# Per-pixel kernel weights spread over channels by row-group matmuls, and products of up to three taps in one vector instruction

### What is the reference?

```python
# layer 0: a 3x3 kernel of its own for every pixel and each of 16 channel groups
t = relu(batchnorm(einsum('bchw,oc->bohw', gn(x), w1)))          # 256 -> 64 channels
weight = einsum('bchw,oc->bohw', t, w2) + b2                       # 64 -> 9 taps x 16 groups
patches = stack([pad(gn(x))[:, :, i:i+H, j:j+W] for i in 3 for j in 3])
x = x + (weight * patches).sum(over the 9 taps)                    # x: (16, 256, 56, 56) float32
# layer 1: an ordinary 3x3 convolution with binary weights
bin_w = mean(abs(w)) * sign(w)                                     # 256 x 256 x 3 x 3
x = x + conv3x3(gn(x), bin_w, padding=1)
```

### What does the change do?

Rows of a block are stored with one border column between them: a block is 8 rows of 57, or 456 elements, and a shift by a tap is a plain offset into one run of elements. All matmuls of a block run over 456 columns; the convolution's used 440 or 448, and left out the border rows. The nine spreading matmuls, each with 96 rows of weights in and a wait of its own, become three groups of three. In a group each matmul reads its own 32 rows and writes a bank of its own. A group waits until VectorE has used all three banks of the group before; the first group of a block waits for the last term of the block before (`last_ready`). VectorE multiplies three taps, then two and the middle one, then two and the last one; there are eight product slots. `low_rows(g, 1)` moves to the end of the block before, and `low_rows(g, 2)` comes right after the first products. The convolution's low half is no longer stored with a scale of its own, so both halves use one copy of the sign weights, and `split` goes through one PSUM bank, one channel tile at a time. GpSimd adds the taps in a slightly other order.

```diff
+WP = W + 1
+WIDE = ROWS * WP
+FLAT = HP * WP + 4
...
         X = sb("X", [P, 2, KT, PIX])
-        X1 = sb("X1", [P, 2, KT, PIX])
-        XN = sb("XN", [P, KT, HP, HP])
-        HL = sb("HL", [P, 2, HP, KT, HP], F16)
-        PROD = sb("PROD", [P, RING, KT, BLK])
-        T = sb("T", [P, 2, BLK], F16)
-        WH = sb("WH", [TPT * WROWS, 2, BLK], F16)
-        WZ = sb("WZ", [TPT * WROWS, 2, WT, BLK], F16)
-        CW = sb("CW", [P, 2, KT, TAPS, KT * P], F16)
+        X1 = sb("X1", [P, 2, KT, NB * WIDE])
+        XN = sb("XN", [P, KT, FLAT])
+        HL = sb("HL", [P, 2, KT, FLAT], F16)
+        PROD = sb("PROD", [P, TAPS - 1, KT, WIDE])
+        T = sb("T", [P, 2, WIDE], F16)
+        WH = sb("WH", [TPT * WROWS, 2, WIDE], F16)
+        WZ = sb("WZ", [TPT * WROWS, 2, WT, WIDE], F16)
+        CW = sb("CW", [P, KT, TAPS, KT * P], F16)
...
-        HID, WTILE, BCAST, SCR, CONV = 0, 1, 2, 4, 6
-        STAT = slice(BLK, BLK + 2)
+        HID, WTILE, BCAST, UP, CONV = 0, 1, 2, 5, 6
+        STAT = slice(WIDE, WIDE + 2)
...
+        PRODUCED = (3, 3, 3, 5, 6, 5, 8, 8, 9)
+
+        ADD_ORDER = (0, 1, 2, 3, 5, 4, 6, 7)
...
+        def tap_of(j, k):
+            di, dj = divmod(k, 3)
+            start = WP * (ROWS * j + di) + dj
+            return slice(start, start + WIDE)
...
+                    for i, k in enumerate(ADD_ORDER[1:], 1):
+                        if i > 1:
+                            pool.wait_ge(added, g * SUMS + i)
                         if k < SUMS - 1:
-                            pool.wait_ge(prod_done, g * TAPS + k + 1)
+                            pool.wait_ge(prod_done, g * TAPS + PRODUCED[k])
                         else:
                             pool.wait_ge(last_ready, g + 1)
-                        pool.tensor_tensor(acc, PROD[:, 0, :, :] if k == 1 else acc, PROD[:, k % RING, :, :], ALU.add
-                                           ).then_inc(added, 2 if k == 1 else 1)
+                        pool.tensor_tensor(acc, PROD[:, 0, :, :] if i == 1 else acc, PROD[:, k, :, :], ALU.add
...
+            def split(n, parity, b, t):
+
+                if b == 0 and t == 0:
                     act.wait_ge(chain[1], (n + 1) * STEPS)
                 g = n * NB + b
-                if later(g):
-                    act.wait_ge(low_ready, g)
-                act.wait_ge(last_ready, slot)
-                last_reader = (n - 1) * NB + min(b + 1, NB - 1) + 1
-                if later(last_reader):
-                    act.wait_ge(conv_done, last_reader * KT)
-                src = X1[:, parity, :, cols_of(b)]
-                act.activation(PS[:, SCR:SCR + KT, 0:BLK], src, ACT.Identity, bias=NORM_UP[:, 1, parity, 1:2],
-                               scale=NORM_UP[:, 1, parity, 0:1])
-                act.activation(HL[:, 0, rows_of(b), :, 1:1 + W].rearrange("p r t c -> p t r c"),
-                               src.rearrange("p t (r c) -> p t r c", c=W), ACT.Identity,
-                               bias=NORM[:, 1, parity, 1:2], scale=NORM[:, 1, parity, 0:1]).then_inc(split_ready, 1)
...
+            def shifted(j, k, count=1, step=1):
+
+                one = XN[:, :, tap_of(j, k)]
+                return bass.AP(one.tensor, one.offset, [list(one.ap[0]), [step, count], list(one.ap[1]), list(one.ap[2])])
+
+            def weights(k, count=1, step=1):
+
+                banks = slice(BCAST + k % TPT, BCAST + k % TPT + step * (count - 1) + 1, step)
+                return PS[:, banks, 0:WIDE].unsqueeze(2).to_broadcast([P, count, KT, WIDE])
+
+            def products(g, parity, j, row):
+
+                dve.wait_ge(bcast_done, g * WT + row + 1)
+                slots_free(g, row)
+                if row == 0:
+                    dve.tensor_tensor(PROD[:, 0:3, :, :], weights(0, 3), shifted(j, 0, 3), ALU.mult).then_inc(prod_done, 3)
+                elif row == 1:
+                    dve.tensor_tensor(PROD[:, 3:6:2, :, :], weights(3, 2, 2), shifted(j, 3, 2, 2), ALU.mult
+                                      ).then_inc(prod_done, 2)
+                    dve.scalar_tensor_tensor(out=PROD[:, 4, :, :], in0=weights(4)[:, 0, :, :], scalar=BACK[:, parity, 0:1],
+                                             in1=XN[:, :, tap_of(j, 4)], op0=ALU.add, op1=ALU.mult).then_inc(prod_done, 1)
                 else:
-                    dst = PROD[:, k % RING, :, :]
-                dst = dst.rearrange("p t (r c) -> p t r c", c=W)
-                if k == TAPS // 2:
-
-                    for t in range(KT):
-                        ins = dve.scalar_tensor_tensor(out=dst[:, t], in0=weights, scalar=BACK[:, parity, 0:1],
-                                                       in1=shifted[:, t], op0=ALU.add, op1=ALU.mult)
-                else:
-                    both = weights.rearrange("p (t r) c -> p t r c", t=1).to_broadcast([P, KT, ROWS, W])
-                    ins = dve.tensor_tensor(dst, both, shifted, ALU.mult)
-                ins.then_inc(prod_done, 1)
+                    dve.tensor_tensor(PROD[:, 6:8, :, :], weights(6, 2), shifted(j, 6, 2), ALU.mult).then_inc(prod_done, 2)
+
+            def last_product(g, j):
+
+                if not early(g):
+                    dve.wait_ge(prod_done, g * TAPS + SUMS)
+                elif g > 0:
+                    dve.wait_ge(added, g * SUMS)
+                dve.tensor_tensor(LAST if early(g) else LAST_TAP, weights(8)[:, 0, :, :], XN[:, :, tap_of(j, 8)], ALU.mult
+                                  ).then_inc(prod_done, 1)
...
+            def low_half(n, b, t):
+
+                if t == 0:
+                    dve.wait_ge(split_ready, n * NB + b + 1)
+                dve.wait_ge(up_ready, (n * NB + b) * KT + t + 1)
+                dve.tensor_tensor(pixels_of_one(HL[:, 1, t, inner(b)]), pixels_of_one(PS[:, UP, 0:WIDE]),
+                                  pixels_of_one(HL[:, 0, t, inner(b)]), ALU.subtract).then_inc(low_ready, 1)
...
+                    g, buf_here = n * NB + j, (parity + j) % 2
+                    if im.here:
+                        dve.wait_ge(xn_ready, n * NB + min(j + 1, NB - 1) + 1)
+                        products(g, parity, j, 0)
+                    if isinstance(n, int) and (n, j) == (1, 0):
+                        channel_scales()
+                    if j == 1 and im.before:
+                        scale_and_bias(1, n - 1, 1 - parity)
+                    if im.here:
+                        low_rows(g, 2, buf_here)
+                    if last_conv_block(im, j):
+                        residual(*last_conv_block(im, j), 1)
+                    if nxt:
+                        low_activations(next_g, buf)
+                    if j == 4 and im.after:
+                        channel_stats(0, n + 1)
+
+                    if im.here:
+                        products(g, parity, j, 1)
+                    if nxt:
+                        low_rows(next_g, 0, buf)
+                    if conv_block(im, j):
+                        residual(*conv_block(im, j), 0)
+                    if j >= 1 and im.before:
+                        low_half(n - 1, j if j > 1 else 0, 0)
+                    if j == 1 and im.before:
+                        low_half(n - 1, 0, 1)
+                    if j == 0 and im.before:
+                        channel_stats(1, n - 1)
+
+                    if im.here:
+                        products(g, parity, j, 2)
+                    if j >= 1 and im.before:
+                        low_half(n - 1, j, 0 if j == 1 else 1)
+                    if im.here:
+                        last_product(g, j)
+                        if not early(g):
+                            final_term(g, parity, PROD[:, SUMS - 1, :, :], LAST_TAP)
+                    if j == 4 and im.after:
+                        group_variance(0, n + 1)
+                    if nxt:
+                        low_rows(next_g, 1, buf)
+                    if j == 1 and im.before:
+                        low_half(n - 1, 1, 1)
+                    if j == 0 and im.before:
+                        group_variance(1, n - 1)
+                    if im.here and early(g):
+                        dve.wait_ge(tensor_added, (g + 1) * len(TENSOR_TAPS))
+                        final_term(g, parity, LAST, EARLY_SUM)
+                    if j == 4 and im.after:
+                        scale_and_bias(0, n + 1, 1 - parity)
...
-            def broadcast(g, buf, k):
-
-                if k % TPT == 0:
-                    pe.wait_ge(z_ready, g * WT + k // TPT + 1)
-                last_use = g * TAPS + k - 1
-                if later(last_use):
-                    pe.wait_ge(prod_done, last_use)
-                pe.matmul(PS[:, BCAST + (buf + k) % 2, 0:BLK], SEL[:, k % TPT, :], WZ[:, buf, k // TPT, :],
-                          start=True, stop=True).then_inc(bcast_done, 1)
-
-
-
-            MIDDLE = TAPS // 2
-            tile_order = [(t, k, h) for t in range(KT) for k in range(TAPS) if k != MIDDLE for h in range(2)]
```

(151 more changed lines are left out.)

119 lines of the change are left out of this document (36 added, 83 removed).

### Where does the old version spend its time?

One profiled execution on the slowest core, in us unless ns is written; L12 is line 12 of the kernel. 1 busy time (PEld: TensorE's weight loads), 2 busy tenths in 40 slices (PEclk: granted clock), 3 DMA queues, 4 the chain that ended last, 5 costly groups with the idle time before them and its releaser, 6 DMA issues.

```text
span 2252.0 us, 33586 instructions
## 1 busy us (share of the span) xinstructions
PE 2152.1 (96%) x10404; PEld 1078.3 (48%) x10404; DVE 1896.9 (84%) x2578; ACT 1191.4 (53%) x1893; POOL 1609.4 (71%) x770
## 2 busy tenths in 40 slices
PE   5779999999999999999999999999999999999999
PEld 2335454544545454554545445454554545455544
DVE  7998898988889898888999888988888989888621
ACT  6665464654636455463645546465564646545320
POOL 4667787877878777787877778787787878778600
PEclk9999999999999999999999999999999999999999
DMA  4100202011020200101020020202002020000010
GB/s 165 57 1 17 82 26 82 25 53 56 25 83 26 82 27 24 76 33 76 26 82 26 25 84 26 82 25 82 27 25 83 26 82 25 25 26 25 28 39 33
DMA packets 36915, 108.15 MB, mean 48 GB/s; under 512 B 2944, under 2 KB 32224, under 8 KB 32736
## 3 DMA queue, kind: packets, MB, share of 16 engines
q1 hardware_dynamic: 36704, 105.62, 12.3%
HBM read 54.23 MB, written 51.38 MB: 47 GB/s over the span
## 4 chain that ended last, share of the span: by engine, by line
PE 80%; DVE 11%; POOL 4%; issue 3%; DMA 0%; SPq 0%; ACT 0%; DVEq 0%; POOLq 0%; ACTq 0%
PE PS L781 61%; PE PS L756 7%; PE PS L734 6%; PE PS L745 5%; DVE PROD L579 4%; POOL X L337 3%; DVE TMP L530 1%; DVE WZ L598 1%; DVE MSQ L519 1%; DVE PS L579 1%; POOL X L294 1%; DVE X L579 0%; DVE HL L605 0%; DVE X L613 0%; DMA X<-identity_dram 0%
## 5 line engine op out<-in xcount | busy, mean ns | idle before, releaser
L781 PE MATMUL PS<-HL,CW 128*128 128x440 f16 (+2 forms) x8064 | 1727.0, 357 | 2.9 <-DVE X L585 2.9
L337 POOL TENSOR_TENSOR X<-X,PROD 128x896 f32<-128x896 f32 x618 | 1292.1, 2091 | 212.2 <-DVE PROD L585 120.3
L781 PEld LDWEIGHTS PS<-HL,CW 128*128 128x128 f16 x8064 | 781.9, 97 | 811.6 <-issue 45.8
L579 DVE TENSOR_TENSOR PROD<-PS,XN 128x896 f32<-128x896 f32 x784 | 849.6, 1085 | 167.9 <-PE PS L756 143.2
L407 ACT ACTIVATE WH<-PS,B,MASK 96x448 f16<-96x448 f32 x336 | 241.5, 719 | 619.2 <-PE PS L745 618.9
L350 ACT ACTIVATE JUNK_X<-X 128x784 f16<-128x784 f32 (+1 forms) x464 | 411.0, 889 | 10.7 <-POOL X L337 10.7
L337 POOL TENSOR_TENSOR X<-PROD 128x896 f32<-128x896 f32 x103 | 220.0, 2136 | 231.8 <-DVE PROD L579 231.8
L756 PE MATMUL PS<-WZ,SEL 96*128 96x448 f16 x1008 | 359.2, 356 | 7.7 <-DVE PROD L579 2.9
L745 PE MATMUL PS<-T,W 128*96 128x448 f16 x672 | 187.3, 361 | 66.1 <-DVE WZ L598 63.7
L598 DVE SCALAR_TENSOR_TENSOR WZ<-PS,B,WH 96x448 f16<-96x448 f32 x336 | 225.8, 672 | 7.9 <-ACT WH L407 7.9
L613 DVE SCALAR_TENSOR_TENSOR X<-PS,CSC,X 128x448 f32<-128x448 f32 x224 | 150.9, 674 | 96.3 <-PE PS L781 96.3
(11 more groups left out here) (64 smaller groups left out, 769.4 us busy)
## 6 DMA issues: line engine op xcount, KB each, us to landing
out_dram<-X SPq DMA_DIRECT2D x112, 448.0 KB, 2.9
X<-x_dram SPq DMA_DIRECT2D x30, 1568.0 KB, 9.8
X<-x_dram SPq DMA_DIRECT2D x4, 784.0 KB, 6.6
X<-conv_w_dram SPq DMA_DIRECT2D x1, 2304.0 KB, 11.6
W2F<-w2t_dram SPq DMA_DIRECT2D x1, 144.0 KB, 7.5
W<-w1t_dram SPq DMA_DIRECT2D x1, 128.0 KB, 7.9
SEL<-sel_dram SPq DMA_DIRECT2D x1, 72.0 KB, 6.9
GAVG<-group_avg_dram SPq DMA_DIRECT2D x1, 64.0 KB, 8.2
```

Source lines behind the costliest of these rows:

```text
L337: pool.tensor_tensor(acc, PROD[:, 0, :, :] if k == 1 else acc, PROD[:, k % RING, :, :], ALU.add).then_inc(added, 2 if k == 1 else 1)
L579: ins = dve.tensor_tensor(dst, both, shifted, ALU.mult)
L781: ins = pe.matmul(grid(PS[:, CONV + o, 0:BLK])[:, r0:r1, c0:c1], CW[:, h, t, k, P * o:P * (o + 1)], HL[:, h, ROWS * b + di + r0:ROWS * b + ...
```

### What were the times without the change?

| | |
|---|---|
| median of 3 runs | 2252.59 us (2251.87 to 2254.38) |
| profiled execution's own time, and its span | 2253.83 us, 2252.0 us |
| PE (TensorE matmul) busy | 2152.1 us, 96% |
| DVE (VectorE) busy | 1896.9 us, 84% |
| POOL (GpSimd) busy | 1609.4 us, 71% |
| ACT (ScalarE) busy | 1191.4 us, 53% |
| granted TensorE clock, share of full speed | 0.989 |

### Did it help?

Run time went up by 6.7%.

The changed kernel takes 2405.51 us (median of 4 runs, 2404.71 to 2407.91) against 2253.27 us before: ratio 1.0675, 95% interval 1.0662 to 1.0689, slower by 152 us. The profiled execution spans 2403.0 us.

What follows compares the result with a forecast made beforehand. TensorE's fixed program was taken to bound the time; with the new chain, an image takes 7 x 17.8 + 7 = 132 us, 2 us less, so 15.5 images give -31 us: 2225 us, range 2150 to 2280.

Steps and rivals of the forecast that it cites:

- TensorE's own program gets shorter: TensorE, each block: spreading falls from 1.8 to about 0.6 us, convolution stays within 3%, leaving about 17.5 us a block.
- The new wait makes a loop that takes the gain back: First spreading group waits for the previous block's last term; the chain through weight tile 2 and VectorE takes 17.6 us.
- forecast 2 us of idle time: VectorE, each block: idles about 2 us after the first products, before `low_rows(g, 2)`.
- The statistics add 6 to 8 us an image: VectorE: statistics that it can't put into its idle time after the first products add 6 to 8 us an image.
- 15.5 images: Whole run: 2 us less an image, over 15.5 images, gives -31 us.
- Early blocks "up to 5 us": The nine early blocks, bound by VectorE, get the same kind of chain and cost up to 5 us.
- The strongest way to the other side: A group's spreading matmuls don't overlap, or ScalarE delays weight tiles: 0.4 us or more a block, 2275 us; slower 0.31.

### Why was the prediction wrong?

The forecast was 2225 us (2150 to 2280), faster; measured were 2405.5, against 2253.3 before. The forecast was a sum by images: seven blocks of 17.8 us and 7 us for the statistics, 132 us an image, and up to 5 us more for the nine early blocks. Measured are seven times 18.46 us and 14.0 us, 143.2 us an image, and 14.4 us for the early blocks. An ordinary block here is one without statistics (blocks 3 and 6, counted from 0); the last term is VectorE's last addition in a block.

*TensorE's own program gets shorter: right.* Forecast was 18.6 to about 17.5 us a block by spreading three taps at once; measured 17.87. A convolution matmul over 456 contiguous columns takes 194 ns where one over 440 or 448 strided columns took 197, and a group of three spreading matmuls 0.30 us where three single ones took 0.58 to 0.60. The forecast left out about 0.1 us in front of each group (eight convolution matmuls occupy 1.64 us there, 1.55 elsewhere).

*The new wait makes a loop that takes the gain back: right in kind, too small.* The first spreading group of a block waits for the last term of the block before. From there the forecast followed the work through weight tile 2 and VectorE back to the last term, and got 17.6 us, at most 17.8. Measured on this path are 18.06 us: 5.5 until ScalarE takes the tile, 0.8 on ScalarE, 11.6 on VectorE and 0.14 back to TensorE. But a second path, through tile 0 of the next block, which TensorE makes 10.4 us behind the first group, is 0.40 us longer, and it sets the 18.46 us. Moving tile 2 alone left the ordinary block 6 at 18.46 us, moving tile 0 too brought blocks 3 to 6 to 17.9 to 18.3. With all 96 weight rows read again by every spreading matmul, TensorE's own program was about 69 us longer over the run, and the kernel only 21 us slower. The forecast 2 us of idle time on VectorE behind the first products are 0.87.

*"The statistics add 6 to 8 us an image": this step failed most.* Seven ordinary blocks are 129.2 us, an image takes 143.2, so 14.0 us, twice the forecast. Of these 11.0 lie in blocks 1 and 2, which went from 35.2 to 47.9 us together. In block 1 the loop also holds VectorE's chain of small instructions for the scale and bias of the second norm (4.9 us, 2.0 before the change), one more low half of the convolution's input, and a 2.8 us wait for the high half (`split`), which ScalarE runs behind four partial sums. Before, spreading was double-buffered tap by tap and TensorE could run ahead: a late block 1 was made up in block 2 (16.3 us). In the changed kernel TensorE stands 5.3 us until the last term and then starts block 2 at half its clock.

The two terms together make 11.6 us an image, or about 171 us in the 14.7 images behind the early blocks, of the 180 us between forecast and measurement: 7.0 an image by the statistics, 4.6 by the ordinary loop. Two inputs of the sum were off as well, by little: an image took 133.1 us before the change as a mean, where the forecast had read 134.0 from one stretch, and it counted 15.5 images.

*Early blocks "up to 5 us":* 14.4 us. With weight tiles 2 and 0 made one group of 8 matmuls earlier, and the split put ahead of the partial sums in block 1, 9.1 of them were gone.

*The strongest way to the other side* named spreading matmuls that don't overlap, or ScalarE's pieces delaying weight tiles, at 0.4 us a block, 2275 us. The matmuls do overlap (0.30 us for three). ScalarE's sums did delay the work, but in one block of seven, at 2.8 us, and what they held up was the split and not a weight tile.

The main cause of the measured outcome is therefore the new order of waits, and for the most part no added work: three alterations of order (the split ahead of the partial sums in block 1, weight tiles 2 and 0 one group of matmuls earlier), with every instruction of the changed kernel kept, gave back 127 of the 152 us (2405.5 to 2278.7), 50 of them by the order of the split and the four sums in one block of seven. That VectorE's statistics lie in the loop was shown by shortening them: 31.6 us for 14.7 images. A part of the loss goes through TensorE's clock, which falls behind the waits. The mean granted clock went from 0.989 to 0.969; as it knows two levels, full and half, that is some 50 us at half before and 150 after. By this estimate the clock accounts for at most 50 of the 152 us; no run separates it from the waits that precede it. What holds the last 26 us over the kernel before is only narrowed down: blocks 1 and 2 still take 23.8 and 20.4 us, 18.8 and 16.3 before. A buffer that would let TensorE spread before the last term was not tried, nor were the three alterations on the kernel before.

### What carries over to other kernels?

When a change merges several small hand-overs into one large one, or makes a double buffer single, draw the loop of waits that it closes and walk it for every kind of block, the one with the extra work above all; the busy shares (all lower here) say nothing of it. If a loop has several paths, the last wait in front of its end names the longest one: here 0.40 us for tile 0, which the trace of the changed kernel showed, while the larger wait of 0.87 us for tile 2 stood earlier and set nothing. Moving a shorter path shows nothing, and can make the longer one longer (block 3 went from 18.46 to 19.19 us). The order in an engine with spare time (ScalarE at 51%) can still cost 2% of the whole (50 us).

### What did the runs show of the hardware?

Small VectorE instructions can take as long as one of GpSimd. The changed kernel's timeline of both engines, in block 1:

```profile
1017.76 2.17 DVE L555 SCALAR_TENSOR_TENSOR TMP<-RS,VAR 128x1 f32<-128x1 f32 x1
1019.96 0.15 DVE L557 TENSOR_SCALAR MSQ<-TMP 128x1 f32<-128x1 f32 x1
1020.15 1.97 DVE L558 TENSOR_TENSOR NORM<-RS,MSQ 128x1 f32<-128x1 f32 x1
```

```profile
1017.80 2.11 POOL L362 TENSOR_TENSOR X<-PROD 128x912 f32<-128x912 f32 x1 [3.73 <-DVE PROD L595]
1019.99 2.11 POOL L362 TENSOR_TENSOR X<-X,PROD 128x912 f32<-128x912 f32 x1
```

The instructions on one element per partition that read two tensors in SBUF end just after GpSimd's addition ends (1019.93 against 1019.91, 1022.12 against 1022.10), the one with a single tensor takes 0.15 us. The Trainium skill, "SBUF — State Buffer", "Who interferes with whom", has the rule: a VectorE instruction with two SBUF inputs contends with a GpSimd instruction that reads SBUF, and the port pair that they share is an exclusive lock. The trace agrees: both wait out a whole addition of 2.11 us. For the second norm the change made it dearer: three products become ready at once, GpSimd adds without a gap, and two instructions of the chain behind them are caught where it was one, for 1.08 us (L530), before. The first norm's chain, in another block, got cheaper: its L530 took 2.07 us, and the same instruction takes 1.15 now.

TensorE's clock falls behind a pause that the loop makes. After the 5.32 us wait (windows of the changed kernel; length, five engines' busy time, then the granted clock):

```profile
1183.60:1186.60 3.00, 3.00 (x8) 1.35 (x9) 2.77 (x1) 0.00 (x0) 1.00 (x2) 0.50 0.00 0
```

The clock is 0.50 of full speed, the lower level of 1.2 GHz, and eight convolution matmuls take 3.01 us, not 1.55. The Trainium skill, "TensorE: Matmul & The Clock Gate", "HAM oscillation — how this bites in real kernels", tells of the same pattern: there waits for DMA between bursts of matmuls make every burst start cold. Here the waits are for VectorE, once or twice an image. The kernel before had such stretches too, but fewer: its mean granted clock is 0.989, that of the changed kernel 0.969.
